# The real stream first, the imaginary first matrix in two halves, and the top units whole behind the imaginary values

### What is the reference?

```python
def enc(W1, b1, g, be, W2, b2):                    # x: 1024 x 2048; W1, W2: 2048 x 2048
    h = gelu(ln(x @ W1.T + b1, g, be))
    return (h @ W2.T + b2).reshape(B, 4, 512)      # N = 4 states of D = 512
sr, si = enc(er_...), enc(ei_...)                  # real and imaginary stream
qr, kr, vr = (sr @ W.T + b, 512 x 512, for q, k, v) # in 8 heads of 64
qi, ki, vi = (the same of si)
ar = qr . kr + qi . ki ;  ai = qi . kr - qr . ki   # per head, 4 x 4
w = softmax(sqrt(ar**2 + ai**2 + 1e-8) / 8)
out_r, out_i = w @ vr, w @ vi
attn_r, attn_i = out_r @ Wo_r.T + bo_r, out_i @ Wo_i.T + bo_i
R = attn_r @ int_Wr - attn_i @ int_Wi ; I = attn_r @ int_Wi + attn_i @ int_Wr   # for each state
# cosines between the states' phases, weighted by 4 x 4 strengths from embedding tables; a normalised sum
# two measuring matrices, amplitudes, a post layer with layer norm and gelu: z, 512 wide
h = relu(concat([z, x]) @ W_top1 + b_top1)         # W_top1: 2560 x 512; its last 2048 rows are the top units
y = relu(h @ W_top2 + b_top2) @ W_top3
```

### Which lines change?

The units come as W1r, half of W1i (b = 0, 1), W2r, then W1i b = 2, k_r, W1i b = 3, q_r, v_r, W2i, k_i, q_i, v_i, and the four top units. The gelus and turns of the streams, the statistics and the scores are placed anew to fit; v_r, before behind the top units, now comes before W2i. The hidden values h and the encoded states s_t have room for one stream instead of two, and the real and imaginary values change rooms. The top units are no longer split: TensorE takes them whole, in fp32, against x, which GpSimd's queue loads once more (1 MB) into room that h leaves. The measuring matrices come through the ring and no longer have slots of their own. STORED only keeps the place of each unit in memory as it was.

```diff
@@ -42,19 +42,25 @@
 UNITS = [("W1r", b, g) for b in range(G) for g in range(G)]
-UNITS += [("W1i", b, g) for b in range(G) for g in range(G)]
+UNITS += [("W1i", b, g) for b in range(2) for g in range(G)]
 UNITS += [("W2r", n, g) for n in range(N) for g in range(G)]
-UNITS += [("k_r",), ("q_r",)]
+for _b, _name in enumerate(("k_r", "q_r")):
+    UNITS += [("W1i", _b + 2, g) for g in range(G)] + [(_name,)]
+UNITS += [("v_r",)]
 UNITS += [("W2i", n, g) for n in range(N) for g in range(G)]
-UNITS += [("k_i",), ("q_i",)] + [("top", 0, g) for g in range(G)] + [("v_r",), ("v_i",)]
+UNITS += [("k_i",), ("q_i",), ("v_i",)] + [("top", 0, g) for g in range(G)]
 UNITS += [("int_r", 0), ("int_i", 0), ("o_r",), ("o_i",)] + [("int_" + ri, n) for n in range(1, N) for ri in STREAMS]
...
 U_OF = {unit: u for u, unit in enumerate(UNITS)}
-STORED = {u: u for u in range(len(UNITS))}
+LAST_UNIT = len(UNITS) - 1
+_laid = [("W1" + ri, b, g) for ri in STREAMS for b in range(G) for g in range(G)]
 for _ri in STREAMS:
-    STORED[U_OF["k_" + _ri,]], STORED[U_OF["q_" + _ri,]] = U_OF["q_" + _ri,], U_OF["k_" + _ri,]
-LAST_UNIT = len(UNITS) - 1
+    _laid += [("W2" + _ri, n, g) for n in range(N) for g in range(G)] + [("q_" + _ri,), ("k_" + _ri,)]
+_laid += [("top", 0, g) for g in range(G)] + [("v_r",), ("v_i",), ("int_r", 0), ("int_i", 0), ("o_r",), ("o_i",)]
+_laid += [("int_" + ri, n) for n in range(1, N) for ri in STREAMS] + [("meas_r",), ("meas_i",), ("post",), ("top_z",)]
+STORED = {U_OF[unit]: k for k, unit in enumerate(_laid)}
 def width(u):
...
@@ -76,12 +77,15 @@
         _turn.append(_u)
-TURN_BEFORE = {U_OF["W1i", 0, 0] + 4 + 3 * b: [("turn_h_r", b)] for b in range(G)}
-for _b in range(G):
-    TURN_BEFORE[U_OF["W2r", 0, 0] + 4 + 3 * _b] = [("turn_h_i", _b)]
+TURN_BEFORE = {U_OF["W1i", 0, 2] + 2 * b: [("turn_h_r", b)] for b in range(G)}
+for _n in range(N):
+    TURN_BEFORE.setdefault(U_OF["W2r", _n, G - 1] + 2, []).append(("turn_s_r", _n))
+TURN_BEFORE[U_OF["W2i", 0, 1]] = [("turn_h_i", G - 1)]
 for _n in range(N - 1):
-    TURN_BEFORE.setdefault(U_OF["W2r", _n + 1, 1], []).append(("turn_s_r", _n))
     TURN_BEFORE.setdefault(U_OF["W2i", _n + 1, 1], []).append(("turn_s_i", _n))
+TURN_AFTER = {("q_r", N - 1): ("turn_h_i", 0), ("v_r", 0): ("turn_h_i", 1), ("v_r", 2): ("turn_h_i", 2)}
+TURN_AFTER["k_i", 0] = ("turn_s_i", N - 1)
 TASKS = []
...
@@ -91,10 +95,10 @@
...
             TASKS.append((_unit[0], _n))
-            if _unit[0][0] == "k" and _n == 0:
-                TASKS.append(("turn_s_" + _unit[0][2], N - 1))
-TASKS.insert(len(TASKS) - 1, ("turn_out_r", 0))
+            if (_unit[0], _n) in TURN_AFTER:
+                TASKS.append(TURN_AFTER[_unit[0], _n])
+TASKS.append(("turn_out_r", 0))
 TASKS += [("o_r", 0), ("turn_out_r", 1), ("turn_at_r", 0), ("o_r", 1), ("turn_out_i", 0), ("rr", 0), ("o_i", 0),
...
@@ -127,14 +131,13 @@
-HOME_AFTER = {U_OF["o_r",]: ("v_r", N - 1), U_OF["o_i",]: ("v_r", N - 1), U_OF["meas_r",]: ("v_i", N - 1),
-              U_OF["meas_i",]: ("v_i", N - 1)}
+HOME_AFTER = {U_OF["o_r",]: ("v_i", N - 1), U_OF["o_i",]: ("v_i", N - 1)}
 SUM_SLOT = [(U_OF["v_i",] + 1 + k % 3) % HI_SLOTS for k in range(N)]
-SUM_AFTER = [("top", 0, G - 2), ("top", 0, G - 1), ("v_r", N - 1), ("ss", 0)]
+SUM_AFTER = [("W2i", N - 1, G - 1), ("k_i", N - 1), ("q_i", N - 1), ("ss", 0)]
 TURNED_SUM_SLOT = U_OF["v_i",] % HI_SLOTS
@@ -158,14 +161,14 @@
...
         _place(_task, 4 + _task[1])
-    elif _kind in ("q_r", "k_r"):
-        _place(_task, (0, 1, 2)[(_task[1] + N * (_kind == "q_r")) % 3])
+    elif _kind in ("k_r", "q_r", "v_r"):
+        _place(_task, _task[1])
     elif _kind == "turn_columns":
...
         _next += 1
-SMALL_ORDER = ("k_r", "q_r", "k_i", "q_i", "v_r", "v_i")
+SMALL_ORDER = ("k_r", "q_r", "v_r", "k_i", "q_i", "v_i")
 def small_index(name, n):
@@ -261,7 +264,7 @@
 def value_of(m, ri):
-    return (m.z[:, :] if ri == 0 else m.late[:, 0, :]).rearrange("p (n d) -> p n d", n=N)
+    return (m.late[:, 0, :] if ri == 0 else m.z[:, :]).rearrange("p (n d) -> p n d", n=N)
 def small_result(m, name, n):
...
@@ -508,16 +510,24 @@
...
             pe.wait_ge(s.s_lo, C * (ri * N + n + 1))
-            group(out, m.s_t[:, ri, :, n * D:(n + 1) * D], u, True, False)
+            group(out, m.s_t[:, :, n * D:(n + 1) * D], u, True, False)
             add_bias(out, (name,)).then_inc(s.tensor_done, 1)
-            if (name, n) == ("v_i", N - 2):
-                turn_out(0, 0)
-            if name[0] == "k" and n == 0:
-                turns([("turn_s_" + name[2], N - 1)])
+            if (name, n) in TURN_AFTER:
+                turns([TURN_AFTER[name, n]])
     def turn_out(ri, n):
...
         turn(("turn_out_" + STREAMS[ri], n), q_of(m, ri, n))
+    def top_unit(g):
+        out = begin(("top", 0)) if g == 0 else bank(m, ("top", 0))
+        wait_loaded(U_OF["top", 0, g])
+        pe.wait_ge(s.x_back, 16 * G)
+        last = whole(out, m.x_back[:, g * D:(g + 1) * D], raw_of(m, U_OF["top", 0, g]), g == 0, False)
+        if g == G - 1:
+            last = add_bias(out, ("top", 0))
+        last.then_inc(s.tensor_done, 1)
     def turn_columns():
...
@@ -529,10 +539,13 @@
...
         turns(TURN_BEFORE.get(u, []))
-        if len(UNITS[u]) == 3:
+        if UNITS[u][0] == "top":
+            top_unit(UNITS[u][2])
+        elif len(UNITS[u]) == 3:
             wide_unit(u)
...
             projection(u)
+    turn_out(0, 0)
     def output(ri, n):
...
...
@@ -838,20 +851,20 @@
...
     x_hi(3)
-    w1_i, w2_r, w2_i = U_OF["W1i", 0, 0], U_OF["W2r", 0, 0], U_OF["W2i", 0, 0]
-    gelu_at = {w1_i + 4 + 3 * b: (0, b) for b in range(G)}
-    gelu_at.update({w2_r + 4 + 3 * b: (1, b) for b in range(G)})
-    rows_at = {w2_r + 3 + 4 * n: (0, n) for n in range(N)}
-    rows_at.update({w2_i + 3 + 4 * n: (1, n) for n in range(N)})
-    s_hi_at = {w2_r + 6 + 4 * n: (0, n) for n in range(N - 1)}
-    s_hi_at.update({w2_i + 6 + 4 * n: (1, n) for n in range(N - 1)})
-    for u in range(U_OF["top", 0, 0]):
+    gelu_at = {U_OF["W1i", 0, 2] + 2 * b: (0, b) for b in range(G)}
+    gelu_at.update({U_OF["W2i", 0, b - 2]: (1, b) for b in range(2, G)})
+    rows_at = {U_OF["W2" + STREAMS[ri], n, G - 1]: (ri, n) for ri in range(2) for n in range(N)}
+    s_hi_at = {p + 3: (ri, n) for p, (ri, n) in rows_at.items() if (ri, n) != (1, N - 1)}
+    for u in range(U_OF["v_i",]):
         if u == 1:
...
             nc.scalar.copy(m.columns[:, :], bank(m, ("turn_columns",))[:, 0:4]).then_inc(s.columns_taken, 1)
-        split_hi(u + AHEAD)
-        if u in (w1_i, w2_r):
-            deviation(STREAMS.index(UNITS[u - 1][0][-1]))
+        if u + AHEAD <= U_OF["v_i",]:
+            split_hi(u + AHEAD)
+        if UNITS[u] == ("W1i", 0, 0):
+            deviation(0)
+        if UNITS[u] == ("q_r",):
+            deviation(1)
         if u in rows_at:
...
@@ -863,25 +876,21 @@
...
                 take_small(name, n)
-                if name[0] == "k" and n == 0:
-                    encoded_hi(STREAMS.index(name[2]), N - 1)
-    split_hi(U_OF["top", 0, 3])
-    split_hi(U_OF["v_r",])
+                if (name, n) == ("k_i", 0):
+                    encoded_hi(1, N - 1)
+                if (name, n) in (("q_r", N - 1), ("v_r", 0)):
+                    gelu(1, int(name == "v_r"))
+                    hidden_hi(1, int(name == "v_r"))
     magnitude(0)
-    split_hi(U_OF["v_i",])
+    take_small("v_i", 0)
     exponential(0)
-    take_small("v_r", 0)
-    take_small("v_r", 1)
-    take_small("v_r", 2)
+    take_small("v_i", 1)
+    take_small("v_i", 2)
     magnitude(1)
-    take_small("v_r", 3)
+    take_small("v_i", 3)
     exponential(1)
-    for n in range(N):
-        take_small("v_i", n)
-        if n == N - 2:
-            out_turned(0, 0)
+    out_turned(0, 0)
     attention_rows(0, 0)
...
...
@@ -1230,47 +1239,48 @@
...
     make_biases()
-    w1_r, w1_i, w2_r, w2_i = (U_OF[job, 0, 0] for job in ("W1r", "W1i", "W2r", "W2i"))
-    statistics_at = {w1_r + G * (b + 1): (0, b) for b in range(G)}
-    statistics_at.update({w1_i + G * (b + 1): (1, b) for b in range(G)})
-    normalise_at = {w1_i + b: (0, b) for b in range(G)}
-    normalise_at.update({w2_r + b: (1, b) for b in range(G)})
-    hidden_at = {w1_i + 6 + 3 * b: (0, b) for b in range(G)}
-    hidden_at.update({w2_r + 6 + 3 * b: (1, b) for b in range(G)})
-    lo_at = {w2_r + 7 + 4 * n: (0, n) for n in range(N - 1)}
-    lo_at.update({w2_i + 7 + 4 * n: (1, n) for n in range(N - 1)})
-    lo_at.update({U_OF["k_r",]: (0, N - 1), U_OF["k_i",]: (1, N - 1)})
-    for u in range(U_OF["top", 0, 0]):
+    statistics_at = {U_OF["W1" + STREAMS[ri], b, G - 1] + 1: (ri, b) for ri in range(2) for b in range(G)}
+    normalise_at = {U_OF["W1i", 0, b]: (0, b) for b in range(G)}
+    hidden_at = {U_OF["W1i", 0, 3] + 2 * b: (0, b) for b in range(G)}
+    hidden_at.update({U_OF["W2i", 0, b - 2]: (1, b) for b in range(2, G)})
+    lo_at = {U_OF["W2" + STREAMS[ri], n, G - 1] + 4: (ri, n) for ri in range(2) for n in range(N)}
```

(55 more changed lines are left out.)

### What did one profiled run look like?

How to read it: one execution, slowest core, us unless ns; L and a number is a source line. 1 busy time by engine, 2 the same in 40 slices (tenths; PEclk the granted TensorE clock), 3 DMA queues, 4 the chain that set the end, 5 groups by cost and what they waited for, 6 DMA issues and landing times.

```text
span 453.5 us, 4497 instructions; the slowest of 8 cores (449.2 to 453.5 us)
## 1 busy us (share of the span) xinstructions
PE 410.0 (90%) x1722; PEld 306.3 (68%) x1722; DVE 339.5 (75%) x306; ACT 244.9 (54%) x290; POOL 16.0 (4%) x22
## 2 busy tenths in 40 slices
PE   0989997999989879999999999999899699968987
PEld 0667775887767768788777788875454255858856
DVE  1778777978897977499777999999797874793030
ACT  2566566788779889345777538232423355311232
POOL 2500000000000000000000000110000000000000
PEclk9999999899999989999999999999999899989998
DMA  7999999999999977239999328699978912000000
GB/s 215 321 345 343 340 340 342 327 338 343 343 346 326 311 257 278 94 104 312 335 344 341 139 92 249 186 311 305 310 217 277 232 47 69 2 0 1 0 0 1
DMA packets 15223, 103.01 MB, mean 227 GB/s; under 512 B 2057, under 2 KB 2190, under 8 KB 2914
## 3 DMA queue, kind: packets, MB, share of 16 engines
q1 hardware_dynamic: 13394, 93.85, 61.7%
q0 software_dynamic: 1520, 8.74, 7.6%
q10 hardware_dynamic: 288, 0.13, 0.1%
HBM read 102.72 MB, written 0.00 MB: 226 GB/s over the span
## 4 chain that ended last, share of the span: by engine, by line
PE 51%; DMA 21%; DVE 12%; ACT 11%; issue 4%; SPq 1%; ACTq 0%; DVEq 0%
PE banks L438 26%; DMA raw<-in_units 21%; PE banks L449 13%; DVE lo L1003 7%; ACT hi L727 4%; PE banks L651 3%; ACT full L748 2%; PE banks L465 2%; PE banks L457 2%; PE banks L677 2%; PE banks L636 2%; PE banks L601 2%; ACT late L924 1%; DVE h L1003 1%; ACT L748 1%
## 5 line engine op out<-in xcount | busy, mean ns | idle before, releaser
L1003 DVE TENSOR_TENSOR lo<-raw,hi 128x2048 fp32r<-128x2048 f32 x74 | 168.5, 2289 | 48.9 <-ACT hi L727 48.9
L727 ACT CAST hi<-raw 128x2048 fp32r<-128x2048 f32 x74 | 140.9, 1914 | 55.6 <-DMA raw<-in_units 52.5
L438 PE MATMUL banks<-hi,x 128*128 128x512 f32 x288 | 74.4, 401 | 13.1 <-ACT hi L727 13.1
L438 PEld LDWEIGHTS banks<-hi,x 128*128 128x128 f32 x288 | 54.0, 192 | 26.5 <-issue 15.2
L438 PE MATMUL banks<-hi,h 128*128 128x512 f32 x256 | 65.7, 400 | 0.6 <-ACT hi L727 0.6
L438 PEld LDWEIGHTS banks<-hi,h 128*128 128x128 f32 x256 | 48.3, 192 | 10.9 <-issue 1.0
L438 PE MATMUL banks<-hi,s_t 128*128 128x512 f32 x192 | 53.0, 397 | 0.0
L438 PE MATMUL banks<-lo,x 128*128 128x512 f32 x144 | 42.1, 415 | 3.9 <-DVE lo L1003 3.5
L438 PEld LDWEIGHTS banks<-hi,s_t 128*128 128x128 f32 x192 | 35.9, 188 | 8.4 <-issue 0.2
L438 PEld LDWEIGHTS banks<-lo,x 128*128 128x128 f32 x144 | 26.8, 195 | 15.0 <-DVE lo L1003 10.0
L438 PE MATMUL banks<-lo,h 128*128 128x512 f32 x128 | 34.6, 392 | 1.8 <-DVE lo L1003 1.6
(11 more groups left out here) (153 smaller groups left out, 419.9 us busy)
## 6 DMA issues: line engine op xcount, KB each, us to landing
raw<-in_units SPq DMA_DIRECT2D x84, 1024.0 KB, 11.0
sums<-in_units POOLq DMA_DIRECT2D x8, 1024.0 KB, 13.1
home<-in_units SPq DMA_DIRECT2D x4, 1024.0 KB, 11.9
z<-in_x SPq DMA_DIRECT2D x4, 256.0 KB, 10.7
raw<-in_top SPq DMA_DIRECT2D x1, 512.0 KB, 3.2
rows<-in_bias_rows POOLq DMA_DIRECT2D x1, 256.0 KB, 3.5
prod<-in_bias_rows POOLq DMA_DIRECT2D x2, 38.0 KB, 7.8
identity<-in_identity ACTq DMA_DIRECT2D x1, 64.0 KB, 6.7
```

The costliest lines, as they stand in the source:

```text
L438: product = nc.tensor.matmul(out, stationary[:, of, c * P:(c + 1) * P], w[part][:, c, :], start=start and here == (passes[0], 0), stop=sto ...
L727: nc.scalar.copy(split_of(m, u)[0], raw_of(m, u)).then_inc(s.hi_done, 1)
L1003: return nc.vector.tensor_tensor(out, whole, hi.bitcast(F32), ALU.subtract)
```

### What were the times without the change?

| | before |
|---|---|
| time, median of 3 runs | 460.01 us (459.63 to 464.33) |
| span of the profiled execution, slowest core | 453.5 us (cores 449.2 to 453.5) |
| TensorE matmuls busy | 410.0 us, 90% |
| VectorE busy | 339.5 us, 75% |
| ScalarE busy | 244.9 us, 54% |
| moved by DMA | 103.01 MB, mean 227 GB/s |
| share of the last chain | PE 51%, DMA 21%, DVE 12%, ACT 11% |

### What did the forecast say?

The prediction took transfers as the bound until about 160 us, then TensorE to 190 us. Its terms, 6 - 2.8 - 1.4 - 1.5 + 2.7 = 3 us, plus 2 us from W2i, gave 460 - 5 = 455 us, 80% range 446 to 465.

### Faster or slower?

The kernel now needs 2.2% more time.

The changed kernel took 471.7 us (470.21 to 476.69) where the kernel before took 462.17 us on the same chip: ratio 1.0225, 95% interval 1.0125 to 1.0326. It is slower; by how much the two comparisons do not agree, and the profiled executions stand between them, 15.0 us by the medians over the cores (451.5 and 466.5 us). Executions in which one die ran at a lower clock are left out of the ratios, but in each of the four of the changed kernel in the second comparison two to four cores had a mean granted clock of 0.91 to 0.93 and ended last. The span of the slowest of its other cores was about 466 us, that of the kernel before 454 us; so 1.0372 is too high a mark there, and some 12 us (an estimate from these spans) is the better one.

What follows compares the result with a forecast made beforehand.

Steps and rivals of the forecast that it cites:

- That the part before k_r is paced by the transfers and ends four units sooner: Up to k_r: with 44 units instead of 48 ahead, k_r starts near 155 us against 163, 8 us gained.
- The 2 us for the closer gelus: Before k_r: the real gelus are packed closer, so 6 us of gain were counted instead of 8.
- the forecast 6 us: Before k_r: the gain counted for bringing the real projections four units forward, 8 us reduced to 6 for closer gelus.
- Waits for the imaginary hidden values at the start of W2i, 1.5 us: Start of W2i: waits for the imaginary hidden values cost 1.5 us.
- 2 us back from small waits of W2i: In W2i: small waits shrink, 2 us gained.
- The prediction's strongest counter-case: Around v_r: real scores and imaginary hidden values collide, TensorE waits there and in W2i, 466 us; slower by over 1%: 0.23.
- Whole top units, 2.8 us: Top units: eight fp32 matmuls take 3.43 us against 2.73, 2.8 us more on TensorE over four units.
- an uncovered turn, 1.4 us: At the first output: its turn is no longer covered by a product, costing about 1.4 us.
- 2.7 us back from VectorE's spared splits by way of the attention: After q_i: VectorE, spared four splits, carries the scores; some 2.7 us of gain reach the end through the attention.

Runs made afterwards that it cites:

- the second comparison: The unaltered changed kernel timed again against the kernel before, on another chip beside the last two experiments: 472.13 us, ratio 1.0372 (1.0331 to 1.0414).

### Why was the prediction wrong?

The prediction was 455 us, 5 us faster; the kernel became slower, by 2.3% in one comparison and 3.7% in another, and by 15.0 us in the medians over the cores of the profiled executions. **The main cause is the halving of the imaginary first matrix.** With the matrix whole in front of W2r again, and v_r early and the top units whole and last as changed, the kernel took 458.35 us against 472.13 us for the changed kernel on the same chip: 1.0050 of the kernel before instead of 1.0372. These times are of the slowest core; by the medians over the cores of the profiled executions the difference is 9.3 us in that pair and 12.8 us in another.

Where the time lies is seen when the span is cut at the starts of k_r, W2i, k_i and the first output product (us, medians over the cores). So that each stretch holds the same work as in the changed kernel, four units (10.9 us on TensorE) are taken off in front of k_r and put behind it in the kernels that have the matrix whole, and v_r (12.1 us) is counted where it now stands.

| stretch | before | changed, two profiles | matrix whole, two profiles |
|---|---|---|---|
| up to k_r | 160.4 | 165.2, 162.2 | 157.3, 157.1 |
| k_r to W2i | 48.6 | 51.8, 51.2 | 49.3, 50.1 |
| W2i | 47.7 | 50.4, 50.0 | 47.3, 46.8 |
| k_i to the first output product | 49.7 | 53.1, 53.2 | 53.2, 53.3 |
| from there to the end | 145.1 | 146.0, 146.7 | 146.6, 146.7 |

*That the part before k_r is paced by the transfers and ends four units sooner: this is the step that failed.* It was forecast that k_r would start near 155 us and that 8 us would be gained, of which 2 were taken off because the real gelus stood closer. In the changed kernel k_r starts at 165.2 us (162.2 in the second profile); counted with the same work that is 2 to 5 us behind the kernel before, and 5 to 8 us behind the kernel with the matrix whole. The 2 us for the closer gelus were the term that decided, and far too small. The forecast took "paced by the transfers" as a property of the stage. It holds only while a block of hidden values is made in the time of the units laid over it. Half of W1i is 8 units instead of 16, so the four real hidden blocks come every two units, about 6.3 us of transfers at 332 GB/s, and the first two units after W1r instead of four. A block's loop (gelu on ScalarE, two splits on each engine, h on VectorE, then the next gelu into the same buffer) took 7.0 us, and the first one was late by a square root queued behind a unit that had only just landed, which stood there before too but had four units over it. TensorE waited 6.5 and 3.9 us, no raw slot came free meanwhile, and the DMA fell to 267 GB/s from 80 to 100 us. In a stretch paced by transfers such time is not made up later.

That both waits of this stretch matter is measured: with the statistics one unit earlier the 6.5 us wait fell to 1.25 us, yet k_r moved by 1.7 to 4.7 us only, since waits of 3.6 and 2.6 us for the last two blocks took its place. Whether the halving would gain the forecast 6 us if all of these waits were gone was not tried.

*Waits for the imaginary hidden values at the start of W2i, 1.5 us, and 2 us back from small waits of W2i:* the mechanism was named, the waits were three times as large (2.45 and 2.21 us), and W2i did not shrink but grew from 47.7 to 50.4 us. VectorE went through 14 us of scores (199.8 to 213.8 us) while a finished gelu block waited, and ScalarE waited 9.5 us behind it. With three of the four real scores placed later, the stretches up to and in W2i were together 4 to 5 us shorter. This loss hangs on the halving too: with the matrix whole and the scores in the same order W2i took 47.3 and 46.8 us, as the scores were done 7 us before W2i began. The prediction's strongest counter-case, 466 us by this collision, had the right side but the smaller of the two losses. The earlier statistics and the later scores together took the kernel to 461.63 us, 1.0142 of the kernel before.

*Whole top units, 2.8 us, an uncovered turn, 1.4 us, and 2.7 us back from VectorE's spared splits by way of the attention:* together 1.5 us of loss; the stretch from k_i to the first output product lost 3.4 us. As work the top units were as forecast (13.89 us for the four), but they hardly cost anything by themselves. With most of three of them left out the time hardly fell (468.97 to 472.34 us in its three fastest executions, against 471.19 to 473.80 us): TensorE then waited 7.6 us for the first weighted values and 3.1 us for o_r. VectorE did gain, 32.4 us from its first sum of queries to the first output (285.8 to 318.2) instead of 39.0 (265.2 to 304.3), but it did not reach the end. The prediction did not see that o_r, whose slot lies where the states s_t were, can now be asked for only after v_i; in the kernel before, v_r's end released it. It landed at 320.8 us, the last of the three things that the first output product needs. That an earlier o_r would bring this stretch back was not tried.

With the matrix whole this stretch is as long as in the changed kernel, but k_r is 3.1 to 3.3 us ahead of the kernel before, and the two leave the 0.5%, some 2 us. Part of that lead is a wait of 2.3 us for ScalarE's copy of an encoded state that every core of the kernel before has near 162 us; with the turns of these states placed anew it is 0.5 to 1.3 us.

TensorE's clock took its part. The granted clock of the window from 60 to 110 us fell from 0.97 to 0.93 of full speed, and from 100 to 120 us it was 0.83; behind the 3.85 us wait eight matmuls took 3.78 us instead of 1.98, the lower of the two levels, 1.2 instead of 2.4 GHz, while behind the 2.45 us wait they took 2.08 us and the clock had stayed up. The Trainium skill, TensorE: Matmul & The Clock Gate, Part 1, says that "the default state is throttled, and activity releases the throttle"; the trace agrees. An idle of 2 to 7 us thus cost up to 2.5 us more than itself (3.78 + 1.78 against 1.98 + 1.07).

Within the first wait, 1.28 us is the load of the square root's table on ScalarE, which the kernel before has too. The Trainium skill, ScalarE: Activation LUTs, What ACT_TABLE_LOAD costs, gives about 1283 ns for the load and 1380 ns more for a drain; the trace agrees with the first (76.74 to 78.03 us) and shows no room for the second, as the cast before it had ended at 76.72 us.

### What carries over to other kernels?

Before work is taken from between two dependent steps, price the loop that was hidden there: the time of one block through all its engines, with the splits in their orders and the shared buffer, against the units now laid over it. In a stretch paced by transfers through a ring, an idle of the consumer becomes idle of the DMA, and is not made up. And taking one of several waits in a row away, or the work that fills a wait, mostly shows the next one: leave it out once and see what the engine waits for then.

### What did the runs show of the hardware?

Two executions of one kernel can differ by a few microseconds before k_r and hardly behind it: the changed kernel began k_r at 165.2 us in one and 162.2 us in the other, and from there to the first output product it took 155.3 and 154.4 us (medians of the cores); with the matrix whole k_r began at 168.2 and 168.0 us. A stage paced by the memory has to be compared by its own milestones, in several executions.

A transfer of 1 MB to a home slot took 14.03 us from issue to landing at v_i's end, in a queue with other large transfers, and 15.65 us in the kernel without most of the top units; the median of raw units was 9.8 us. In this kernel the first matrix of a new stage has to be asked for that much ahead.
